# One batch of each hop's row gathers moved from GpSimd's indirect DMA to register-addressed DMAs of SyncE

## What was changed

For each hop, the 1,024 rows of batch 47 (counted from 0) are no longer gathered by GpSimd. SyncE loads four row numbers at a time from the table `far_row` in SBUF into four registers and issues four DMAs of one row each, with the row of the source addressed from the register. 256 such units are spread over 46 turns of SyncE's loop, 5 or 6 a turn (20 or 24 rows), ahead of the stores of the turn. The rows land in a buffer of their own, `gx_s`, and count on one new semaphore a hop. Four older semaphores are merged to make room for them. The diff, without that merging:

```diff
@@ -1187,6 +1186,14 @@
                                      normed[k % 3][:, j, :], None, bounds_check=N - 1, oob_is_err=False
                                      ).then_inc(put_rows[k % 3], 16)
 
+        SPB = NB - 2
+        ROW_UNITS = 128 * B // 4
+        gx_s = sb("gx_s", [128, B * D])
+        rows_landed_s = [sem(f"h_rows_in{i}") for i in range(4)]
+
+        def units(b):
+            return range(b * ROW_UNITS // (SPB - 1), min((b + 1) * ROW_UNITS // (SPB - 1), ROW_UNITS))
+
         PIECES = [(b, 0, B) for b in range(NB - 1)] + [(NB - 1, 0, B // 2), (NB - 1, B // 2, B)]
         NPC = len(PIECES)
         RUNS = 2 * NPC - 1
@@ -1232,13 +1239,29 @@
 
             def landed(b):
 
-                n = (slot(b, 4, h) + 1) * B * 16
+                per_hop = len([k for k in range(b % 4, NB, 4) if k != SPB])
+                n = (h * per_hop + b // 4 + 1) * B * 16
                 return n - (h + (b == NB - 1)) * B // 2 * 16 if b % 4 == (NB - 1) % 4 else n
 
-            def gxv(i):
-                return gx[i].rearrange("p (j f) -> p j f", j=B)
-
-            def hop_sync(sp):
+            def wait_rows(v, b):
+                if b == SPB:
+                    v.wait_ge(rows_landed_s[h], 128 * B * 16)
+                else:
+                    v.wait_ge(g_in[b % 4], landed(b))
+
+            def gxv(b):
+                return (gx_s[:, :] if b == SPB else gx[b % 4]).rearrange("p (j f) -> p j f", j=B)
+
+            def fetch_rows(sp, regs, b):
+                for n in units(b):
+                    p, c = n // (B // 4), n % (B // 4) * 4
+                    sp.load(regs, far_row[p:p + 1, SPB * B + c:SPB * B + c + 4])
+                    for i in range(4):
+                        row = sp.snap(regs[i], min_val=0, max_val=M - 1)
+                        sp.dma_start(gx_s[p:p + 1, (c + i) * D:(c + i + 1) * D], source[bass.DynSlice(row, 1), :]
+                                     ).then_inc(rows_landed_s[h], 16)
+
+            def hop_sync(sp, regs):
                 if h == 1:
                     sp.wait_ge(x_out, 16)
                 elif h:
@@ -1256,6 +1279,13 @@
                             sp.dma_start(xp[b % 3], rows(x1s, b)).then_inc(xp_in[b % 3], 16)
                     if h < 3 and b < NB:
                         d_load(sp, done + b + 1)
+                    if b == 0:
+                        if h == 0:
+                            sp.wait_ge(far_row_set, 1)
+                            sp.wait_ge(f_out, 16)
+                        else:
+                            sp.wait_ge(x_out, h * 16)
+                    fetch_rows(sp, regs, b)
                     if h == 3 and b >= 1:
                         sp.wait_ge(o_res, b)
                         sp.dma_start(rows(res_d, b - 1), res[(b - 1) % 3][:, :, :]).then_inc(x1_out[(b - 1) % 3], 16)
@@ -1289,7 +1319,7 @@
                 for b in range(NB):
                     if b >= 4:
                         g.wait_ge(z_set, done + b - 3)
-                    for j in range(B):
+                    for j in range(B if b != SPB else 0):
                         c = b * B + j
                         g.indirect_dma_start(gx[b % 4][:, j * D:(j + 1) * D], None, source[:, :],
                                              bass.IndirectOffsetOnAxis(ap=far_row[:, c:c + 1], axis=0)
@@ -1403,7 +1433,7 @@
                         else:
                             v.wait_ge(us_set, done + b)
                     return v.tensor_tensor(zf.rearrange("p (h f) j -> p j h f", h=H),
-                                           by_head(gxv(b % 4)[:, c0:c1, 0:D]),
+                                           by_head(gxv(b)[:, c0:c1, 0:D]),
                                            per_head(wt_rest[:, c0:c1, :] if b == NB - 1 else wt[:, b * B + c0:b * B + c1, :]), ALU.mult)
 
                 def go_on(i):
@@ -1435,7 +1465,7 @@
                                            per_head(inv[:, b * B + c0:b * B + c1, :]), ALU.mult)
 
                 for b in range(NB - 1):
-                    v.wait_ge(g_in[b % 4], landed(b))
+                    wait_rows(v, b)
                     weigh(b).then_inc(z_set, 1)
                     if h and b >= 1:
                         add_total(b - 1, 0)
@@ -1529,8 +1559,9 @@
             def _(sp):
                 own_sync(sp)
                 d_load(sp, 0)
+                regs = [sp.alloc_register(f"row{i}") for i in range(4)]
                 for hop_of in hops:
-                    hop_of[0](sp)
+                    hop_of[0](sp, regs)
 
             @block.gpsimd
             def _(g):
```

More of the change, by code:

```diff
@@ L183, in build @@
         tmp1 = sb("tmp1", [128, 1], F32, held)
-        iota_done, idx_a, idx_b, idx_c, idx_zero, ends_in, w_in, u_in, e_sb_in, pad_out = (sem(n) for n in (
-            "iota_done", "idx_a", "idx_b", "idx_c", "idx_zero", "ends_in", "w_in", "u_in", "e_sb_in", "pad_out"))
+        iota_done, idx_a, idx_b, idx_c, idx_zero, ends_in, w_in, e_sb_in = (sem(n) for n in (
+            "iota_done", "idx_a", "idx_b", "idx_c", "idx_zero", "ends_in", "w_in", "e_sb_in"))
         const_set, attr_set, pt_zero, w_t, w_tc, w_m, w_set = (sem(n) for n in (
@@ L250, in _ @@
                     sp.dma_start(idx[LP0:LASTP, d, NS - 1, :], rest[LP0:LASTP]).then_inc(idx_c, 16)
-                sp.dma_start(rows_e[2 * E:2 * E + 8, :], zero[:, :]).then_inc(pad_out, 16)
+                sp.dma_start(rows_e[2 * E:2 * E + 8, :], zero[:, :]).then_inc(far_out, 16)
                 for s in range(NS):
@@ L264, in _ @@
                     if s == 10:
-                        sp.dma_start(wu[:, :], Wu[:, :]).then_inc(u_in, 16)
+                        sp.dma_start(wu[:, :], Wu[:, :]).then_inc(w_in, 16)
                         for i in range(B):
                             sp.dma_start(bu8[:, i, :], bu.rearrange("(o n) -> o n", o=1).to_broadcast([128, D])
-                                         ).then_inc(u_in, 16)
+                                         ).then_inc(w_in, 16)
                     if s == DECODE - 2:
@@ L277, in _ @@
                         sp.dma_start(far_d.rearrange("(p c) -> p c", c=SN), far_pair[:, :]).then_inc(far_out, 16)
-                        sp.wait_ge(far_out, 16)
+                        sp.wait_ge(far_out, 32)
                         sp.dma_start(far_late[:, :, :], far_d[LATE * 2 * ST:NS * 2 * ST]
-                                     .rearrange("(s p c) -> p s c", p=128, c=2 * Q)).then_inc(far_out, 16)
+                                     .rearrange("(s p c) -> p s c", p=128, c=2 * Q)).then_inc(e_sb_in, 16)
                     k = s - SPREAD
@@ L292, in _ @@
                 sp.wait_ge(far_out, 32 + LATE // FAR_STEPS * 16)
-                sp.wait_ge(pad_out, 16)
-                sp.wait_ge(u_in, 16 * (1 + B))
+                sp.wait_ge(w_in, 96 + 16 * (1 + B))
             @block.gpsimd
@@ L412, in messages @@
                         if s == LATE:
-                            act.wait_ge(far_out, 32)
+                            act.wait_ge(e_sb_in, 64)
                         act.copy(pt[i][:, :, :, :].rearrange("p j r w -> p j (r w)")[:, :, FAR:FAR + 2],
```

## What the kernel has to compute

```python
def f(y):
    return jax.ops.segment_sum(y[src3] * e3, dst3, num_segments=N)
k1 = f(x)
k2 = f(x + dt * k1 / 3)
k3 = f(x + dt * (k2 - k1 / 3))
k4 = f(x + dt * (k1 - k2 + k3))
y = x + dt * 0.125 * (k1 + 3 * (k2 + k3) + k4)
return y.reshape(N, -1)
```

## Where the time went without the edit

| what | value |
|---|---|
| median of three runs (lowest to highest) | 4461.35 us (4451.49 to 4465.98) |
| profiled execution, time / span | 4450.02 us / 4448.2 us |
| busy: VectorE, GpSimd, ScalarE, TensorE | 2364.7, 2655.8, 1411.1, 1306.0 us |
| gathers of hop 0 (392, from x1s), first to last start | 1483.9 to 2069.1 us |
| gathers of hops 1 to 3 (1176, from u) | 2101.2 to 4373.5 us |
| one gather: duration, gap to the next | 0.945 us, 0.30 us |
| starts of three weighings in hop 1 that follow a pause | 2491.32, 2527.81, 2563.67 us |
| weighings between the first two of these | 2499.64, 2507.96 us |
| DMA engines' busy share, 1480 to 1780 us, 2400 to 2700 us | 0.33, 0.60 |
| GpSimd busy, 3500 to 3900 us (hop 3) | 276.6 us in 281 instructions |

### One profiled run, no edit

The page is one execution under the profiler, slowest core; times in us unless marked ns, Lnnn a source line. Parts: engine busy times, 40 slices in busy tenths (PEclk is TensorE's granted clock), DMA queues, the critical chain, the costliest instruction groups (busy, mean ns, idle before and its releaser), DMA issues.

```text
span 4448.2 us, 28407 instructions
## 1 busy us (share of the span) xinstructions
PE 1306.0 (29%) x6274; PEld 1053.0 (24%) x6274; DVE 2364.7 (53%) x5790; ACT 1411.1 (32%) x3153; POOL 2655.8 (60%) x2760
## 2 busy tenths in 40 slices
PE   3555564566666322222222222232100000000000
PEld 2545554455555212222122222122000000000000
DVE  5556542455555645555466666566655444434443
ACT  1333333455555222222233333233312222222222
POOL 5455544555554556664666664666756667677766
PEclk7676766788788655555555555555555555555555
DMA  3343336445454333333466555555653323323322
GB/s 75 112 134 122 117 121 144 132 147 162 146 162 139 103 100 119 126 119 115 156 212 213 205 203 174 184 204 203 222 182 123 108 95 109 116 100 109 109 96 80
DMA packets 275540, 622.38 MB, mean 140 GB/s; under 512 B 100402, under 2 KB 143557, under 8 KB 269118
## 3 DMA queue, kind: packets, MB, share of 16 engines
q1 hardware_dynamic: 179784, 421.87, 26.7%
q0 software_dynamic: 94672, 198.33, 15.6%
q10 hardware_dynamic: 912, 0.36, 0.0%
HBM read 318.98 MB, written 310.84 MB: 142 GB/s over the span
## 4 chain that ended last, share of the span: by engine, by line
another core or an unknown queue 24%; DVE 21%; issue 18%; POOL 8%; ACT 6%; PE 4%; DMA 1%; POOLq 0%; DVEq 0%; ACTq 0%
DVE psum L1424 6%; POOL gs L1294 5%; DVE da L1434 3%; POOL out_dram L1186 3%; PE psum L800 2%; DVE tn L1389 2%; DVE stats L909 1%; DVE psum L1405 1%; DVE d_stats L1129 1%; ACT normed L1156 1%; DVE d_res L1124 1%; DVE new_res L905 1%; ACT psum L1360 1%; DVE psum L934 1%
## 5 line engine op out<-in xcount | busy, mean ns | idle before, releaser
L1294 POOL DMA_INDIRECT gs<-u,far_row x1176 | 1123.6, 955 | 526.1 <-issue 371.3
L316 POOL DMA_INDIRECT pt<-in_x_dram,idx x392 | 383.7, 979 | 334.7 <-DMA rows_e<-pt 221.9
L778 POOL DMA_INDIRECT gs<-rows_e,edge_id x392 | 371.0, 946 | 332.1 <-DVE new_res L905 188.1
L1076 PE MATMUL psum<-bu,first_row 128*128 128x384 f32 (+1 forms) x262 | 212.1, 912 | 1195.4 <-DVE d_res L1124 937.4
L1360 ACT ACTIVATE psum<-da 128x512 f32<-128x512 f32 x288 | 172.9, 600 | 1193.2 <-remote 445.8
L1186 POOL DMA_INDIRECT out_dram<-normed,out_idx x392 | 393.7, 1004 | 225.9 <-issue 117.0
L1294 POOL DMA_INDIRECT gs<-x1s,far_row x392 | 372.2, 949 | 215.4 <-issue 131.4
L1424 DVE TENSOR_TENSOR_SCAN psum<-goes_on,psum 128x1024 f32<-128x1024 f32 (+1 forms) x200 | 449.3, 2247 | 15.9 <-remote 9.3
L1405 DVE TENSOR_TENSOR psum<-gs,psum 128x1024 f32<-128x1024 f32 x192 | 233.0, 1214 | 265.8 <-DMA gs<-u,far_row 218.1
L1328 PE MATMUL psum<-last_z,chain 128*128 128x128 f32 x8 | 2.6, 413 | 1251.4 <-DVE last_z L1430 1251.4
L1076 PEld LDWEIGHTS psum<-bu,first_row 128*128 128x128 f32 (+1 forms) x262 | 64.6, 307 | 1244.3 <-DVE d_res L1124 975.0
(11 more groups left out here) (235 smaller groups left out, 4418.8 us busy)
## 6 DMA issues: line engine op xcount, KB each, us to landing
u<-da SPq DMA_DIRECT2D x144, 512.0 KB
rows_e<-pt SPq DMA_DIRECT2D x48, 1056.0 KB
gs<-total SPq DMA_DIRECT2D x98, 512.0 KB
total<-tn SPq DMA_DIRECT2D x96, 512.0 KB
da_d<-da SPq DMA_DIRECT2D x49, 516.0 KB
x1s<-normed SPq DMA_DIRECT2D x49, 512.0 KB
gs<-u SPq DMA_DIRECT2D x49, 512.0 KB
gs<-x1s SPq DMA_DIRECT2D x49, 512.0 KB
```

The costliest lines, as they stand in the source:

```text
L316: g.indirect_dma_start(pt[i][:, j, r, FX:FX + D], None, x[:, :], bass.IndirectOffsetOnAxis(ap=idx[:, r, s, j:j + 1], axis=0)).then_inc(x_i ...
L778: g.indirect_dma_start(gs[b % NG][:, j, :], None, rows_e[:, :], bass.IndirectOffsetOnAxis(ap=edge_id[:, c:c + 1], axis=0)).then_inc(x_in[b ...
L1076: pe.matmul(d_new_psum[0:P, 0:RR * D], first_row[:, 0:P], bu8[:, 0:RR, :].rearrange("p r f -> p (r f)"), start=True, stop=False)
L1294: g.indirect_dma_start(gx[b % 4][:, j * D:(j + 1) * D], None, source[:, :], bass.IndirectOffsetOnAxis(ap=far_row[:, c:c + 1], axis=0)).the ...
```

## Expected

The prediction took VectorE to set the pace of hops 0 to 2 before, and SyncE's queue to limit them after. From 4461 us, minus 10 for the gathers, plus 630 for SyncE: about 5080 us, between 4425 and 6200.

## Measured

Change in run time: +24.9%.

The changed kernel takes 5563.69 us (median of 10 runs, 5520.32 to 5587.95) against 4451.26 us (10 runs, 4444.75 to 4465.98): a ratio of 1.2488, 95% interval 1.2456 to 1.2521, or 1112 us more. It is slower by a quarter. The profiled execution has a span of 5555.0 us, 1107 us above that of before.

The account below looks back on a forecast made before the run.

Parts of the forecast that it names:

- the mechanism in hops 0 to 2: Hops 0 to 2: SyncE's in-order queue becomes the limit, 16.5 us a turn against 12.2, adding 630 us.
- that hop 3 hides the rows: Hop 3: its batch, over 20 us long, should hide SyncE's added row work.
- The removal: GpSimd, 8 of 392 gathers fewer a hop: almost nothing in hops 0 to 2, at most 10 us in hop 3.
- the turn: SyncE's loop, hops 0 to 2: 16.5 us a turn with the rows, against 12.2 before.
- the price put on the rows: SyncE, each turn: 22 row DMAs at 0.56 us, 12.5 us, plus 1.5 us or more for loads and addresses.
- The extra instructions' fetch: SyncE: its added instructions must also be fetched, which can only add; no size given.
- those of 11 us: VectorE, first three hops: pauses of about 11 us after every third batch, while VectorE sets the pace.

## Looking back

### Why the prediction was right, and where it was not

The forecast was slower, 5080 us, between 4425 and 6200, with a chance of 0.65 for slower. The direction held, and so did the mechanism in hops 0 to 2. One step failed: that hop 3 hides the rows. The removal and the turn were undersized, and the price put on the rows came near the truth by two errors that offset each other.

**The main cause.** SyncE's in-order queue became the limit of every hop: in hops 0 to 2 it waited 939 us for others before and 44 us after. Fetching one row costs SyncE 0.42 us (address 0.08, move 0.06, DMA 0.28) and every four rows a register load of 0.59 us; with 22 rows a turn this is 12.6 us. With slow patches, and with the stores and loads behind the rows, a turn takes 17 to 20 us, where a batch took 12 us before. With the same number of DMAs issued from fixed addresses, without the loads and address instructions, the kernel took 4731 us in place of 5564. Those DMAs read consecutive rows, which was not tested apart, but the rows themselves were hardly waited for (24 us in the four hops of the changed kernel, 2 us there). So 833 of the 1112 us are the price of these instructions on SyncE. The other 279 are left for the DMA instructions and the 4096 transfers of 512 bytes; as SyncE hardly waited there either in hops 0 to 2 (some 60 us), its own time is the likelier part. The page "DMA: Bandwidth & Descriptors" of the Trainium skill says under "Issuing engines are not separate DMA queues" that starting DMAs on several engines only saves sequencer time, "which is usually small relative to the DMA itself". This trace is the unusual case: a DMA moves only 512 bytes, and SyncE's time for it, 0.42 us with its address and 4096 times over, is what counts.

**What removing the gathers is worth.** The prediction read GpSimd's 226 us of waiting for VectorE, against 50 us the other way, to mean that the gathers are mostly not the limit, and put the removal at 10 us. With the batch taken from GpSimd and filled by one plain DMA the kernel was 28 us faster (ratio 0.9937, 0.9913 to 0.9962), 14 us of it in hop 3, 9 us in hop 0 and 6 us before the hops, where nothing was changed. The reading of hops 1 and 2 was right (4 us gained, 4 us lost); the term was undersized by 12 to 18 us. It stayed below the 48 us that the batch's share of the time suggests.

**The price of a turn.** The prediction put 16.5 us on a turn: 12.5 for row DMAs at 0.56 us each, 1.5 for loads and addresses, for which it had no row, and 2.5 for the rest. At the medians the rows took 12.6 us where 14 were put, and that this is near was luck: a row DMA took 0.28 us, 6.2 us a turn, half of what was put, and the loads, addresses and moves took 6.4 us, four times what was put. With the slow patches the rows took 15.9 us in the mean of hop 2 (7.0 the DMAs, 8.9 the other instructions). The rest of the turn took 3.5 us where 2.5 were put: a load of `u` that took 0.78 us before takes 1.18 after, and why was not shown. In all a turn came to 907/49 = 18.5 us in hop 2, and hops 0 to 2 grew by 829 us against the 630 forecast. Some 50 to 60 us a hop of that is one slow stretch in the second turn (24 rows in 66 to 75 us). The right mechanism, undersized.

**Hop 3: the step that failed.** The prediction held that hop 3's batch of over 20 us hides a turn of 16 us. Hop 3 grew by 276 us, from 1141 to 1417. With the rows fetched by SyncE in hop 3 alone the kernel took 4734 us, 286 more than before, and all of them lay in that hop. The turn there is not 16 us: while GpSimd issues gathers and scatters back to back for 40 us, SyncE falls from 0.42 us a row to some 4.2 us, each instruction in steps of 0.70 us, mostly from 10 to 18 us after the train's start to 2 to 5 us after its end, so that 20 rows take 39 us. Two turns take 58 us; in a kernel without the scatters, where no train is longer than 10 us after the hop's start (hop 3 in 816 us), they take 33. With GpSimd's trains cut to 10 us by pauses and all of its work kept, the long stretches were gone from hop 3. The prediction carried the cost of a register or DMA instruction over from stretches in which GpSimd had been short, or SyncE had had few instructions to show it.

**The extra instructions' fetch.** The prediction said that fetching them "can only add" and gave no size. The 8 KB fetches went from 122 to 227. The page "Runtime: NRT & Kernel Launch" of the Trainium skill says under "Instruction fetch mechanics" that crossing a block of instructions is mostly hidden. The trace agrees: in turns at 0.42 us a row there is a fetch about every 30 us (three from 2405 to 2465 us). Nor were the steps of 0.70 us waits for fetches. From 2334 to 2402 us, in the long turn in which SyncE took 66 us for 24 rows, no instruction fetch moved at all, so it went from step to step without one. What GpSimd's train holds that SyncE needs stays open.

### What to carry to other kernels

Before moving work to an engine that looks idle, price its queue in its own units: instructions a turn times their start-to-start time, plus what already stands in the queue, against the length of a turn. A row by a register-addressed DMA costs SyncE about 0.57 us here with its share of the load, slow patches left out, and GpSimd's indirect DMA fetches 128 rows in 1.25 us; one is 58 times dearer by the row. And take an engine's slack from a stretch in which its neighbours do what they will do after the change: a turn that fits on average did not fit while GpSimd issued without a pause.

### What the runs showed of the hardware

- While GpSimd issued indirect DMAs back to back, SyncE went through its instructions in steps of 0.70 us, register instructions included (0.04 us otherwise). With trains of 40 us this began 10 to 18 us after the train's start in most cases and lasted until 2 to 5 us after its end, in 22 turns of hop 3. With trains of 8 gathers, 10 us long, it came in patches of up to 6 us, most of them from 6 us after the train's start on. With such trains and pauses of 6 us no stretch was longer than that anywhere.
- ScalarE shows something like it in the kernel before. Its copy L1090 (L1089 after) waited long for no releaser in the program. Waits of ScalarE, before from 1480 to 3308 us, then after from 1480 to 4140 us:

```profile
ACT d_xt L1090 <- remote: 738.8, 49, 27.9
```

```profile
ACT d_xt L1089 <- remote: 38.8, 2, 19.7
```

  These pauses, about every third batch, are those of 11 us that the prediction saw in VectorE and did not explain. One of them ended at 2525.3 us, 2.8 us after the end of a train of 24 gathers that had begun at 2492.8. They fell away when GpSimd's trains became short, in the changed kernel and in the one with pauses, and stayed in the one with the removal alone (720 us in 47 waits). That the trains cause them as well fits this, but hops 0 to 2 were slower in the first two for other reasons, so it was not shown.
- The busy share of GpSimd was not a measure of its weight: taking one 49th of each hop's gathers away gave 0.6%. And the rows on SyncE, which were to fit beside its work in hop 3, cost 276 us there, mostly by its trains.
